# Building the wide one-hots of two scatter stages on ScalarE in two passes, with 40 and 35 columns of a chunk summed in PSUM

**Profile.** How to read it: one execution, slowest core, us unless ns; L and a number is a source line. 1 busy time by engine, 2 the same in 40 slices (tenths; PEclk the granted TensorE clock), 3 DMA queues, 4 the chain that set the end, 5 groups by cost and what they waited for, 6 DMA issues and landing times. The chain is left out here.

```text
span 30019.2 us, 180258 instructions
## 1 busy us (share of the span) xinstructions
PE 10605.8 (35%) x48414; PEld 7550.6 (25%) x48414; DVE 9893.8 (33%) x15404; ACT 1845.8 (6%) x4661; POOL 21974.9 (73%) x18449
## 2 busy tenths in 40 slices
PE   0000000100000066566566666467777765000004
PEld 0000000000000044444344444355555543000003
DVE  2333333122222133433333333333333332333331
ACT  0000000000000010000000000011111110000001
POOL 5776675677777558888888888778888873777775
PEclk9999999555555567666677777678888877555556
DMA  2111111111111112222222222223333323556654
GB/s 73 28 28 28 32 28 27 22 25 25 25 28 25 16 27 28 28 33 34 28 28 28 28 28 28 35 51 45 45 45 44 47 25 113 181 185 189 189 184 124
DMA packets 2135486, 1675.24 MB, mean 56 GB/s; under 512 B 959162, under 2 KB 1929348, under 8 KB 2117460
## 3 DMA queue, kind: packets, MB, share of 16 engines
q0 software_dynamic: 1151008, 593.44, 15.4%
q10 hardware_dynamic: 818050, 577.62, 5.9%
q1 hardware_dynamic: 165554, 493.75, 4.7%
HBM read 971.46 MB, written 692.02 MB: 55 GB/s over the span
## 5 line engine op out<-in xcount | busy, mean ns | idle before, releaser
L1186 POOL DMA_INDIRECT acc<-column_sums,sum_rows x4625 | 8060.2, 1743 | 1515.2 <-issue 1364.5
L716 POOL DMA_INDIRECT gathered<-gat_table,src_index x6250 | 6344.2, 1015 | 2366.1 <-issue 2268.5
L1401 POOL DMA_INDIRECT gathered<-sheaf_table,src_index x3125 | 3326.2, 1064 | 1168.6 <-issue 875.5
L2087 POOL DMA_INDIRECT gathered<-message_table,src_index x3125 | 3104.4, 993 | 1303.9 <-issue 1168.8
L1128 PE MATMUL node_sums<-placed_row,lane_values 128*128 128x392 f32 x9496 | 3540.3, 518 | 32.3 <-DVE placed_row L1117 31.3
L828 PE MATMUL histogram<-high_onehot,low_onehot 128*128 128x98 bf16 x3125 | 368.1, 279 | 8617.2 <-DVE high_onehot L742 6257.6
L828 PEld LDWEIGHTS histogram<-high_onehot,low_onehot 128*128 128x128 bf16 x3125 | 234.8, 131 | 8750.4 <-DVE high_onehot L742 6318.2
L1128 PEld LDWEIGHTS node_sums<-placed_row,lane_values 128*128 128x128 f32 x9496 | 1822.2, 199 | 1219.9 <-issue 160.0
L2107 DVE SCALAR_TENSOR_TENSOR gathered<-gathered,same 128x256 f32<-128x256 f32 x3000 | 1459.3, 486 | 1811.9 <-issue 1234.6
L740 DVE TENSOR_TENSOR low_onehot<-iota_bf,src_low 128x640 bf16<-128x640 bf16 x625 | 513.2, 821 | 3718.3 <-remote 2794.2
L566 PE MATMUL transposed<-ident,last_rows 128*128 128x128 f32 (+3 forms) x5 | 2.2, 442 | 4598.0 <-DVE sums L598 4598.0
(11 more groups left out here) (392 smaller groups left out, 16072.9 us busy)
## 6 DMA issues: line engine op xcount, KB each, us to landing
message_rows<-gathered ACTq DMA_DIRECT2D x250, 1600.0 KB
src_rows<-src_rows SPq DMA_DIRECT2D x225, 640.0 KB
src_rows<-src_rows SPq DMA_DIRECT2D x150, 960.0 KB
gathered<-gat_table,src_index POOLq DMA_INDIRECT x6250
gat_rows<-scanned ACTq DMA_DIRECT2D x25, 3375.0 KB
acc<-column_sums,sum_rows POOLq DMA_INDIRECT x4625
gat_rows<-scanned ACTq DMA_DIRECT2D x25, 2125.0 KB
start_values<-starts SPq DMA_DIRECT2D x50, 1062.5 KB
```

Source lines behind the costliest of these rows:

```text
L716: g.indirect_dma_start(G[b][:, j, :], None, tab, bass.IndirectOffsetOnAxis(ap=IX[b][:, j:j + 1], axis=0)).then_inc(s_g[b], 16)
L1186: g.indirect_dma_start(self.acc[i], bass.IndirectOffsetOnAxis(ap=o.IXS[b][:, j:j + 1], axis=0), o.SV[b][:, j, :], None, compute_op=ALU.add ...
L1401: g.indirect_dma_start(G[b][:, j, :], None, self.tab17, bass.IndirectOffsetOnAxis(ap=IX[b][:, j:j + 1], axis=0)).then_inc(s_g[b], 16)
L2087: g.indirect_dma_start(G[b][:, j, :], None, self.qtab, bass.IndirectOffsetOnAxis(ap=IX[b][:, j:j + 1], axis=0)).then_inc(s_g[b], 16)
```

**Timings so far.**

| | before |
|---|---|
| time, median of 3 runs | 30015.69 us (29999.01 to 30027.07) |
| the profiled execution: its own time / its span | 30020.92 us / 30019.2 us |
| busy, share of the span: GpSimd | 21974.9 us, 73% |
| TensorE (matmul) | 10605.8 us, 35% |
| VectorE | 9893.8 us, 33% |
| ScalarE | 1845.8 us, 6% |
| layer 1's stage, 12000 to 18000 us: TensorE / VectorE / ScalarE / GpSimd busy | 3719.52 / 2303.82 / 545.04 / 4895.15 us, granted clock 0.70 |
| in it: indirect DMAs of GpSimd | 3626, of which 125 gathers and 90 scatters a chunk |
| a gather of layer 1 (L1401), mean of 3125 | 1064 ns |
| layer 2's stage, 20500 to 24000 us: the same | 2654.31 / 1392.18 / 548.04 / 2976.96 us, granted clock 0.86 |
| in it: indirect DMAs of GpSimd | 1717, 95 scatters a chunk |

**Computes.**

```python
# layer 1 (sheaf)
F_s = householder(reflection(x[src], x[dst])); F_d = householder(reflection(x[dst], x[src]))
L_sd = -einsum('eki,ekj->eij', F_s, F_d)
msg_s = coef[:, None] * einsum('eij,ej->ei', L_sd, x[dst])
msg_d = coef[:, None] * einsum('eji,ej->ei', L_sd, x[src])
out = x - zeros.at[src].add(msg_s) - zeros.at[dst].add(msg_d)
...
# layer 2 (message)
m = einsum('ei,ej,ijh->eh', node_features[col], edge_attr, W_msg_tp) * norm
m = silu(m) @ W_msg_lin * norm_lin
agg = segment_sum(m, row, num_segments=12500)      # row = src
...
# layer 3
msg = relu(h[src] @ conv_w + conv_b)
agg = segment_sum(msg, dst, num_segments=12500)
```

**Patch.** VectorE's `onehot` is no longer called in layers 1 and 2. ScalarE builds the same tile as Relu(1 - |iota - row|), in two passes of 1,568 columns, the second in place over the first, with a wait on its own semaphore between them; VectorE gives it the negated rows `LN`, one small operation a chunk. Layer 2 sums 35 columns of a chunk in PSUM where it had 30, layer 1 sums 40 where it had 35, so that 90 and 85 columns are left to the indirect DMAs. In layer 3's scan the semaphore is cleared at the end of each block of 25 columns, and its waits are on constants. `onehot` itself, still used elsewhere, becomes a `tensor_tensor` with a broadcast row.

```diff
-MT2 = 30
-MT = 35
+MT2 = 35
+MT = 40
...
+    def onehot_act(self, a, o, k, b, i):
+        r = (b * o.mt + i) % o.ring
+        if not (first(k, 1) and i < o.ring):
+            a.wait_ge(o.s_tile, k * o.mt + (i - o.ring + 1))
+        self.nc.scalar.activation(o.OW[r], o.IO[:], ACT.Abs, bias=o.LN[b][:, i:i + 1]).then_inc(o.s_abs, 1)
+        a.wait_ge(o.s_abs, k * o.mt + (i + 1))
+        self.nc.scalar.activation(o.OW[r], o.OW[r], ACT.Relu, scale=-1.0, bias=1.0).then_inc(o.s_mv, 1)
...
 # layer 1, ScalarE
+                        def ahead(q):
+                            for i in range(q * ACCS, q * ACCS + o.ring):
+                                self.onehot_act(a, o, k - 1, 1 - b, i)
+                        if not first(k, 1):
+                            a.wait_ge(o.s_lo, k * 1)
+                            ahead(0)
                         for q in range(SG):
                             ...
                             nc.scalar.activation(XT[:], tp[:], ACT.Copy).then_inc(s_xt, 1)
+                            if not first(k, 1):
+                                for i in range(q * ACCS + o.ring, min((q + 1) * ACCS, MT)):
+                                    self.onehot_act(a, o, k - 1, 1 - b, i)
                             for j in range(4):
                                 ...
                                 nc.scalar.activation(R[j % 2][:], pre[j % 2][:], ACT.Relu, bias=b1[:]).then_inc(s_r, 1)
+                            if not first(k, 1) and (q + 1) * ACCS < MT:
+                                ahead(q + 1)
...
 # layer 2, ScalarE, at the end of step s
+                            if s < GR and not first(k, 1):
+                                if s == 0:
+                                    a.wait_ge(o.s_lo, k * 1)
+                                for i in tiles[s]:
+                                    self.onehot_act(a, o, k - 1, 1 - b, i)
...
 # both, VectorE
                         self.src_bits(v, w, o, srcc[:, SC:CH], b)
+                        w(v.tensor_scalar(o.LN[b][:], o.LO[b][:], -1.0, None, ALU.mult))
+                        v.sem_inc(o.s_lo, 1)
...
-                                    self.onehot(v, o, k - 1, 1 - b, i)
...
 # layer 3, VectorE
-                            v.wait_ge(s_v, base + (j + 1))
+                            v.wait_ge(s_v, j + 1)
...
-                        v.wait_ge(s_v, base + (SUB + 1))
+                        v.wait_ge(s_v, SUB + 1)
+                        v.sem_clear(s_v)
                         v.sem_inc(s_done, 1)
```

More of the change, by code:

```diff
@@ L1116, in onehot @@
             v.wait_ge(o.s_tile, k * o.mt + (i - o.ring + 1))
-        v.tensor_scalar(o.OW[r], o.IO[:], o.LO[b][:, i:i + 1], None, ALU.is_equal).then_inc(o.s_mv, 1)
+        v.tensor_tensor(o.OW[r], o.IO[:], bcast(o.LO[b][:, i:i + 1], [P, Q8]), ALU.is_equal).then_inc(o.s_mv, 1)
+    def onehot_act(self, a, o, k, b, i):
[5 more added lines that the diff above has]
+        self.nc.scalar.activation(o.OW[r], o.OW[r], ACT.Relu, scale=-1.0, bias=1.0).then_inc(o.s_mv, 1)
     def tile_sum(self, pe, o, k, b, i):
@@ L1344, in sheaf_edges @@
             self.tile_buffers(c, o, MT, [flat[:, 2 * 16 * 2 * D:2 * 16 * 2 * D + Q8], OW1[:]])
+            o.LN = [sb(f"src_row_negative{b}", [P, MT]) for b in range(2)]
+            o.s_abs, o.s_lo = sem("distances_ready"), sem("src_rows_split")
             VP = sb("matmul_values", [P, MT, D])
@@ L1492, in _ @@
                     chunks(a, NCH, 3, step)
+                    a.wait_ge(o.s_lo, NCH)
+                    for i in range(MT):
+                        self.onehot_act(a, o, NCH - 1, (NCH - 1) % 2, i)
                     for b in range(2):
@@ L1528, in compute @@
                         self.src_bits(v, w, o, srcc[:, SC:CH], b)
+                        w(v.tensor_scalar(o.LN[b][:], o.LO[b][:], -1.0, None, ALU.mult))
+                        v.sem_inc(o.s_lo, 1)
                         def ahead(q):
                             self.lane_values(v, o, k - 1, 1 - b, q, VP)
-                            for i in range(q * ACCS, q * ACCS + o.ring):
-                                self.onehot(v, o, k - 1, 1 - b, i)
                         if not first(k, 1):
@@ L1538, in compute @@
                             if not first(k, 1):
-                                for i in range(q * ACCS + o.ring, min((q + 1) * ACCS, MT)):
-                                    self.onehot(v, o, k - 1, 1 - b, i)
                                 if (q + 1) * ACCS < MT:
@@ L1608, in _ @@
                             self.lane_values(v, o, k, b, i // ACCS, VP)
-                        self.onehot(v, o, k, b, i)
                     self.keep_sums(v, o, XY[:].rearrange("p c f -> p (c f)"), V[:].rearrange("p c f -> p (c f)"))
@@ L1697, in message_edges @@
             self.tile_buffers(c, o, MT2, [sb(f"placed_row{i}", [P, Q8])[:] for i in range(5)])
+            o.LN = [sb(f"src_row_negative{b}", [P, MT2]) for b in range(2)]
+            o.s_abs, o.s_lo = sem("distances_ready"), sem("src_rows_split")
             VT, s_vt = sb("matmul_values", [P, MT2, D]), sem("tile_values_ready")
@@ L1819, in step @@
                                     sums_out(k, b, g)
+                            if s < GR and not first(k, 1):
[3 more added lines that the diff above has]
+                                    self.onehot_act(a, o, k - 1, 1 - b, i)
                     chunks(a, NCH, 3, step)
+                    a.wait_ge(o.s_lo, NCH)
+                    for i in range(MT2):
+                        self.onehot_act(a, o, NCH - 1, (NCH - 1) % 2, i)
                 @block.vector
@@ L1852, in compute @@
                             v.wait_ge(s_vt, k * 2)
+                        if not first(k, 2):
+                            v.wait_ge(o.s_abs, k * MT2 - MT2)
                         self.src_bits(v, w, o, srcc[:, SC:CH], b)
+                        w(v.tensor_scalar(o.LN[b][:], o.LO[b][:], -1.0, None, ALU.mult))
+                        v.sem_inc(o.s_lo, 1)
                         for q in range(GR):
@@ L2094, in scan @@
                         v.wait_ge(s_g[b], turn(k, b, 16 * SUB))
-                        base = k * (SUB + 1)
-                        if not first(k, 1):
-                            v.wait_ge(s_v, base)
                         v.tensor_copy(SM[b][:], self.same[:, ds(k * SUB, SUB)]).then_inc(s_v, 1)
```

**Estimate beforehand.** GpSimd's indirect DMAs were taken to bound both scatter stages. Savings of 650 us in layer 2 and 860 in layer 1, less some 300 of the 1,500 taken back, gave 28,800 us, range 28,450 to 29,700.

**Outcome.** Faster: a run takes 4.0% less time than it did.

The kernel took 28,817.88 us (28,790.57 to 28,830.04, 4 runs) against 30,021.38 us before (29,999.01 to 30,048.46, 4 runs): a ratio of 0.9596, 95% interval 0.9584 to 0.9608, about 1,200 us less. The profiled execution took 28,830.04 us, its span 28,828.3 us.

The account below looks back on a forecast made before the run.

Parts of the forecast that it names:

- GpSimd bounds both stages: Both scatter stages: GpSimd's indirect DMAs set a chunk's time; VectorE waits about 46 us a chunk in layer 2, 70 in layer 1.
- A one-hot on VectorE lengthens the DMA beside it: Scatter stages: a scatter takes 2.31 us beside a VectorE one-hot and 1.55 us without.
- what is left of the disturbance: Chunks after the change: scatters at 1.85 us, gathers at 1.25; 167 us in layer 2, say 320 in layer 1.
- Taking back 300 us, for the other engines' side near balance: Both stages: other engines' work grows to about 320 us a chunk in layer 1, 165 in layer 2; some 300 us deducted.
- ScalarE's cost: ScalarE's one-hot in layers 1 and 2: 1.5 to 1.6 us a pass of 1,568 columns, 3.2 to 3.5 us a one-hot.
- The danger, that TensorE waiting for ScalarE would be granted the half clock: TensorE between tiles: half clock more often, chain some 375 and 225 us a chunk, kernel 31,200 us; slower had chance 0.11.
- Layer 3's scan changes nothing: Layer 3: the scan is off the path since its gathers bound it, so no gain or loss.

**Why the prediction was right, and where a step of it was not.**

The prediction gave 28,800 us (28,450 to 29,700) and the kernel took 28,818 us. The main cause of the gain is that GpSimd's stream of indirect DMAs, the bound of both scatter stages, got shorter in two ways. With only the builder of the one-hots moved to ScalarE, at the old 30 and 35 columns, the kernel took 29,337 us where the one before took 30,076: 739 us come from VectorE's one-hots no longer holding up GpSimd's DMAs. With only the column counts raised to 35 and 40 and the one-hots still on VectorE it took 29,615 us: 461 us come from five scatters fewer in each chunk. Together that is the 1,200 us measured.

- **GpSimd bounds both stages.** Right, and it still does: in 6,000 us of layer 1 after the change its instructions and their 0.30 us gaps fill all of the window, and a chunk takes 331 us (356 before) and in layer 2 171.5 us (194 before).
- **A one-hot on VectorE lengthens the DMA beside it.** Right, and tested both ways. Put back as an unused tensor_scalar of 0.93 us beside each tile, it cost about 510 us; a tensor_reduce of 1.61 us in its place cost nothing (28,819 us). The Trainium skill, SBUF — State Buffer, "SBUF: two separate sides", says that VectorE and GpSimd share one pair of ports, held for a whole instruction by VectorE in its two-port mode, and that GpSimd can then not write the descriptors of its DMAs. The Trainium skill, SBUF — State Buffer, "Who interferes with whom", says that a tensor_scalar can run in such a mode, that a tensor_reduce on trn2 never contends, and that a tensor_tensor with both inputs in SBUF contends with GpSimd's reads only. The traces agree as far as they go: the tensor_scalar held scatters up, the reduce did not, and a two-source one-hot did so only 0.12 us after a scatter's start (2.75 us beside one of 1.78 us against 1.55 us), while a tensor_scalar did so near the scatter's end too. That a scatter reads its row numbers from SBUF at the first moment and writes its descriptors before the second is inferred, not shown.
- **The step that was mis-sized: what is left of the disturbance.** The prediction priced every scatter after the change at the undisturbed 1.85 us with its gap, and every gather at 1.25. They measured 1.91 us in layer 2, and 1.94 and 1.32 in layer 1. So the stages gained 565 and 609 us and not the 650 and 860 forecast. Most of what is left are VectorE's other two-source instructions, which the change leaves where they were. Counted by which instruction was running 0.12 us after an indirect DMA's start, layer 2 lost 61 us above the undisturbed 1.55 us in 2,500 us: 29 to `outer`, 20 to `equal_src`, 9 to `lane_values`. Layer 1 lost 302 us above 1.55 and 0.94 us in 6,000, which is 16.6 us a chunk: 131 to the instructions that write `products` and `src_dst`, up to 4.3 us long, 59 to `equal_src`, 26 to the scans and 19 to `lane_values`; 50 us fall to no running instruction. No run took these away one by one.
- **Taking back 300 us, for the other engines' side near balance.** The size made the sum come out, but by luck: the stages fell short of their forecasts by 85 and 251 us, 336 together, and none of that came from the other engines' side. In 6,000 us of layer 1 and 2,500 of layer 2 GpSimd had no single wait longer than 0.6 us. Less the wait for GpSimd, their work took 331 - 6 = 325 us in layer 1 (forecast 320) and 171.5 - 15 = 156 us in layer 2 (forecast 165). In both stages GpSimd's own, longer-than-forecast DMAs set the time.
- **ScalarE's cost.** Forecast 3.2 to 3.5 us a one-hot, measured 1.59 + 1.51 = 3.10 us. The Trainium skill, ScalarE: Activation LUTs, "What ACT_TABLE_LOAD costs", gives about 280 ns + 0.833 ns a column for a pass with a pointer bias, an estimate of 1.59 us for 1,568 columns, and the trace agrees.
- **The danger, that TensorE waiting for ScalarE would be granted the half clock.** It did not come: the granted clock rose from 0.70 to 0.78 in layer 1 and from 0.86 to 0.95 in layer 2. TensorE had more tiles in shorter chunks, was busy 4,392 us of 6,000 in layer 1 where it had been 3,720, and waited for ScalarE before the tiles only 204 us.
- **Layer 3's scan changes nothing.** Right within what the traces can tell: its gathers took 4,363 us for 4,373 us before, and 4,372 us in the run with the new waits and the old column counts. It was not run alone.

**What to carry to other kernels.**

Where GpSimd's indirect DMAs bound a stage, look in the timeline for those that take longer than the shortest and at what VectorE ran when they started and shortly before they ended; the mean of the group hides it. There the form of a VectorE instruction counts more than its length: a reduce of 1.61 us was free, a tensor_scalar of 1.05 us cost GpSimd 0.43 us and a tensor_tensor of 1.78 us cost it 0.78. It can pay to give such work to an idle engine that does it three times slower, as ScalarE did here with 3.10 us for 1.05 us, as long as its own chain keeps some slack.

**What the runs showed of the hardware that was not expected.**

- A two-source tensor_tensor held up GpSimd's indirect DMAs more than the single-source tensor_scalar of the same columns: with it the kernel before took 30,751 us for 30,076. Rewriting the one-hot to two sources, one of them a broadcast column, made it worse and not better.
- A scatter is stopped at particular moments of its work and not all along it. The first is about 0.12 us after its start: it then waits until the two-source instruction or tensor_scalar that is running ends, and ends 1.43 us after that. The second is near its end, and there only a tensor_scalar held it up (141 of 1,225 scatters in 2,500 us of the kernel before), never a two-source one-hot (0 of 283 that were running then); the scatter ends 0.08 us after the tensor_scalar.
- For the first moment an expected loss can be estimated as length squared over twice the 1.86 us between two scatters. For the two-source one-hot of 1.78 us, which holds a scatter only there, that is 0.85 us beside 0.78 measured. For the tensor_scalars of 1.05 and 0.93 us it is 0.30 and 0.23 beside 0.43 and 0.27, too low, as it leaves the second moment out. By this estimate the loss grows faster than the length, so one long instruction of this kind would be worse than two halves. That inference was not run.
